# Perceiver block on one core: block-diagonal keys and probabilities for the self-attention matmuls

## The diff under test

The key features are copied out of PSUM into a block-diagonal array: for each of the 16 sequences a 128x128 block in which the 32 features of head a stand in the columns of head a, with zeros elsewhere. One matmul of 128 rows, 32 queries and 128 columns then gives the scores of a sequence for four heads, so that a burst has 16 matmuls. The transposed probabilities are spread in the same way (ACT writes the blocks of two sequences, DVE of the other two), and the attend burst also has 16 matmuls. GpSimd clears the four arrays once, in the transition from the cross attention. Scores alternate between banks 0 and 1 of `quad` and sums between banks 2 and 3. There is one `pr` buffer in place of two, `act_buf` shares its place with `pr_t`, and `logits` with `q_rt`.

The order of work changes too. The attend burst of group m comes three groups later instead of two, so that those of groups 1, 2 and 3 lie in `drain`. All four tiles of the next half are normalised ahead of the attention; tiles 2 and 3 go to rows of `v_tok` that are free by then, and not to `xh`. In `drain`, DVE and ACT take over the new order, the weight splits of ACT move behind the new copies, and some half splits on GpSimd change places. The first gate product is cut in two.

The core of the diff:

```diff
@@ -237,15 +236,17 @@
         last_rows = probs_t[:, 0, 0].rearrange("p g n -> p (g n)")
 
         with ExitStack() as small:
-            k_t, q_rt, pr, pr_t = [[sb(f"{name}{i}", [P, HALF], F32, small)[:] for i in range(2)]
-                                   for name in ("k_t", "q_rt", "pr", "pr_t")]
+            k_diag = [sb(f"k_diag{i}", [P, 16, P], F32, small) for i in range(2)]
+            pt_diag = [sb(f"pt_diag{i}", [P, 16, P], F32, small) for i in range(2)]
         h_s = split_pair("h_s", [P, 8, HALF])
         v_tok = [sb(f"v_tok{s}", [P, HT, D]) for s in range(HALVES)]
         xt_s = split_pair("xt_s", [P, KC, HALF])
-        act_buf = [sb(f"act_buf{i}", [P, HALF]) for i in range(2)]
-        sb("gap", [P, P])
+        pr_t = [sb(f"pr_t{i}", [P, HALF]) for i in range(2)]
+        act_buf = pr_t
+        pr = sb("pr", [P, HALF])
         xh = [sb(f"xh{i}", [P, D]) for i in range(2)]
-        logits = sb("logits", [NE, HALF])
+        q_rt = [sb(f"q_rt{i}", [P, HALF]) for i in range(2)]
+        logits = q_rt[0][0:NE, :]
         y = v_tok
 
         passed_pool, passed_dve, passed_sp = sem("passed_pool"), sem("passed_dve"), sem("passed_sp")
...
@@ -552,26 +561,33 @@
             chain.leave(TILES - 1)
 
             low_unit(0)
+            pool.wait_ge(q_now_ready, 2 * TILES)
+            for part in k_diag:
+                pool.memset(part[:], 0.0).then_inc(diag_zero, 1)
             low_heads(TILES - 1, 0)
+            for part in pt_diag:
+                pool.memset(part[:], 0.0).then_inc(diag_zero, 1)
             low_unit(1, (0,))
             power(0, 0, 0)
             power(0, 0, 1)
             low_unit(1, (1,))
             power(0, 0, 2)
+            low_unit(2, (0,))
             low_heads(TILES - 1, 1)
             power(0, 0, 3)
             power(0, 1, 0)
-            low_unit(2, (0,))
+            low_unit(2, (1,))
+            low_unit(3, (0,))
             power(0, 1, 1)
-            low_unit(2, (1,))
+            low_unit(3, (1,))
             power(0, 1, 2)
-            low_unit(3, (0,))
             power(0, 1, 3)
-            low_unit(3, (1,))
             pool.wait_ge(const_in, 64)
+            pool.wait_ge(diag_zero, 4)
             for t in range(HT):
                 add_bias(0, t)
-            low_unit(4)
+            low_unit(4, (0,))
+            low_unit(4, (1,))
             for t in range(HT):
                 add_bias(1, t)
             low_unit(5, (0,))
...
@@ -683,34 +702,55 @@
                 act.activation(v_tok[s][:, t, :], proj_out(use)[:], ACT.Copy
                                ).then_inc(p_free[PROJ_AT[use] % 2], 1)
 
-            def copy_feature(kind, to, layer, s, m):
-                use = (kind, layer, s, m)
+            def copy_keys(layer, s, m):
+                use, n = ("k", layer, s, m), 4 * ATTENTIONS.index((layer, s)) + m
                 act.wait_ge(*proj_full(use))
-                act.activation(to[m % 2], proj_out(use)[:], ACT.Copy).then_inc(p_free[PROJ_AT[use] % 2], 1)
+                if n == 0:
+                    act.wait_ge(diag_zero, 4)
+                for a in range(4):
+                    rows = slice(32 * a, 32 * a + 32)
+                    last = act.activation(k_diag[m % 2][rows, :, rows],
+                                          proj_out(use)[rows, :].rearrange("p (n j) -> p n j", j=SEQ), ACT.Copy)
+                last.then_inc(p_free[PROJ_AT[use] % 2], 1)
+
+            def copy_queries(layer, s, m):
+                use = ("q", layer, s, m)
+                act.wait_ge(*proj_full(use))
+                act.activation(q_rt[m % 2][:], proj_out(use)[:], ACT.Copy).then_inc(p_free[PROJ_AT[use] % 2], 1)
+
+            def diagonal(n):
+                act.wait_ge(pt_ready, n + 1)
+                for b in (0, 1):
+                    rows = slice(32 * b, 32 * b + 32)
+                    last = act.activation(pt_diag[n % 2][rows, :, rows],
+                                          pr_t[n % 2][rows].rearrange("p (n i) -> p n i", i=SEQ), ACT.Copy)
+                last.then_inc(diag_low, 1)
 
             def exp(n):
                 if n < 8:
-                    act.wait_ge(quad_free, QUAD_AT["sc", n] + 1)
+                    act.wait_ge(s_free, n + 1)
                 else:
                     act.wait_ge(shifted, n - 8 + 1)
-                act.activation(pr[n % 2], pr[n % 2], ACT.Exp, scale=SCALE).then_inc(exp_ready, 1)
+                act.activation(pr[:], pr[:], ACT.Exp, scale=SCALE).then_inc(exp_ready, 1)
 
             def high_attend(layer, s, m):
                 n = 4 * ATTENTIONS.index((layer, s)) + m
                 act.wait_ge(at_full, n + 1)
-                act.activation(heads_s[0][:, m, HALF * s:HALF * s + HALF].rearrange("p (t b i) -> p b t i", t=HT, b=4),
-                               quad[:, :, 0:P].rearrange("p b (t i) -> p b t i", t=HT), ACT.Copy).then_inc(at_hi, 1)
+                act.activation(heads_s[0][:, m, HALF * s:HALF * s + HALF], quad[:, 2 + n % 2, :], ACT.Copy
+                               ).then_inc(at_hi, 1)
 
             def attention(layer, s, units_here):
                 first_n = 4 * ATTENTIONS.index((layer, s))
                 for m in range(KC):
-                    copy_feature("k", k_t, layer, s, m)
+                    copy_keys(layer, s, m)
                     if m >= 1:
                         exp(first_n + m - 1)
-                    copy_feature("q", q_rt, layer, s, m)
-                    if m >= 2:
-                        high_attend(layer, s, m - 2)
-                    elif units_here is not None:
+                    if m >= 3:
+                        high_attend(layer, s, m - 3)
+                    copy_queries(layer, s, m)
+                    if m >= 1:
+                        diagonal(first_n + m - 1)
+                    if m < 2 and units_here is not None:
                         high_unit(units_here, (m,))
 
             def tanh(s, j):
...
@@ -828,18 +869,20 @@
                 n = 4 * ATTENTIONS.index((layer, s)) + 3
                 high_tile(nxt_stage, nxt_s, 0)
                 high_tile(nxt_stage, nxt_s, 1)
+                high_attend(layer, s, 1)
                 exp(n)
-                if ahead is not None:
-                    high_unit(ahead, (0,))
                 copy_tokens(nxt_stage, nxt_s, 0)
                 high_attend(layer, s, 2)
                 high_tile(nxt_stage, nxt_s, 2)
+                diagonal(n)
+                if ahead is not None:
+                    high_unit(ahead, (0,))
                 copy_tokens(nxt_stage, nxt_s, 1)
-                high_attend(layer, s, 3)
                 high_tile(nxt_stage, nxt_s, 3)
                 if ahead is not None:
                     high_unit(ahead, (1,))
                 copy_tokens(nxt_stage, nxt_s, 2)
+                high_attend(layer, s, 3)
                 copy_tokens(nxt_stage, nxt_s, 3)
                 high_unit(behind)
 
...
@@ -1036,28 +1085,27 @@
 
             def softmax(layer, s, m):
                 n = 4 * ATTENTIONS.index((layer, s)) + m
-                grid = quad[:, :, 0:P].rearrange("p a (t j) -> p a t j", t=HT)
-                to = pr[n % 2].rearrange("p (a t j) -> p a t j", a=4, t=HT)
-                flat = pr[n % 2].rearrange("p (n j) -> p n j", j=SEQ)
-                most = r_row_max[:].rearrange("p (a t) -> p a t", a=4)
+                grid = quad[:, n % 2, :].rearrange("p (n j) -> p n j", j=SEQ)
+                to = pr[:].rearrange("p (n j) -> p n j", j=SEQ)
+                most = r_row_max[:].unsqueeze(2).to_broadcast([P, 16, SEQ])
                 dve.wait_ge(sc_full, n + 1)
                 if layer == 0:
-                    chain_r.step(dve.tensor_reduce(most, grid, AX.X, ALU.max))
+                    chain_r.step(dve.tensor_reduce(r_row_max[:], grid, AX.X, ALU.max))
                     chain_r.wait()
-                    dve.tensor_tensor(to, grid, most.unsqueeze(3).to_broadcast([P, 4, HT, SEQ]), ALU.subtract
-                                      ).then_inc(quad_free, 1)
+                    wait(dve, pt_ready, n)
+                    dve.tensor_tensor(to, grid, most, ALU.subtract).then_inc(s_free, 1)
                 else:
-                    dve.tensor_tensor(to, grid, causal[:].unsqueeze(1).unsqueeze(1).to_broadcast([P, 4, HT, SEQ]), ALU.add
-                                      ).then_inc(quad_free, 1)
-                    dve.wait_ge(quad_free, QUAD_AT["sc", n] + 1)
-                    chain_r.step(dve.tensor_reduce(r_row_max[:], flat, AX.X, ALU.max))
+                    wait(dve, pt_ready, n)
+                    dve.tensor_tensor(to, grid, causal[:].unsqueeze(1).to_broadcast([P, 16, SEQ]), ALU.add
+                                      ).then_inc(s_free, 1)
+                    dve.wait_ge(s_free, n + 1)
+                    chain_r.step(dve.tensor_reduce(r_row_max[:], to, AX.X, ALU.max))
                     chain_r.wait()
```

(156 more changed lines are left out.)

20 lines of the change are left out of this document (13 added, 7 removed).

## The program it belongs to

```python
x = x + xattn(layernorm(x), ctx_768, mask, Wq, Wk, Wv, Wo)       # 257 context rows for each sequence
x = x + attn(layernorm(x), Wq, Wk, Wv, Wo, bo)                   # exp(s - max) / (sum + 1e-8)
x = x + ffn(layernorm(x), n1, qkv, o, n2, gate, up, down)        # causal attention, then a gated MLP
# s = einsum('bhtd,bhsd->bhts', q, k) / sqrt(32);  out = einsum('bhts,bhsd->bhtd', p, v) @ Wo
```

## The kernel as it stood

| | before |
|---|---|
| time, median of 3 runs | 875.82 us (875.66 to 878.15) |
| profiled execution, its own time | 874.9 us |
| its span | 873.1 us |
| PE busy | 829.0 us (95%) |
| DVE busy | 416.1 us (48%) |
| ACT busy | 291.7 us (33%) |
| POOL busy | 313.1 us (36%) |
| TensorE share of the chain that ended last | 88% |

### One profiled run, no edit

The page is one execution under the profiler, slowest core; times in us unless marked ns, Lnnn a source line. Parts: engine busy times, 40 slices in busy tenths (PEclk is TensorE's granted clock), DMA queues, the critical chain, the costliest instruction groups (busy, mean ns, idle before and its releaser), DMA issues.

```text
span 873.1 us, 24423 instructions
## 1 busy us (share of the span) xinstructions
PE 829.0 (95%) x10486; PEld 656.6 (75%) x10486; DVE 416.1 (48%) x920; ACT 291.7 (33%) x628; POOL 313.1 (36%) x200
## 2 busy tenths in 40 slices
PE   5989899999999999999989998998997999999998
PEld 4867677777777777777767876876875778888886
DVE  5534344444444444437536536546557762535141
ACT  4213333333333333344323223233123342425240
POOL 2522544444444444424361301420502482444420
PEclk9999999999999999999999998998999999999999
DMA  7203111111111111141220100210101232343301
GB/s 273 73 4 90 46 46 45 45 45 45 45 45 45 46 47 47 46 147 50 67 80 5 49 3 27 74 51 4 49 3 29 71 121 73 97 144 94 100 1 48
DMA packets 21939, 52.80 MB, mean 60 GB/s; under 512 B 3056, under 2 KB 9328, under 8 KB 21744
## 3 DMA queue, kind: packets, MB, share of 16 engines
q1 hardware_dynamic: 21872, 51.79, 18.5%
HBM read 49.61 MB, written 2.16 MB: 59 GB/s over the span
## 4 chain that ended last, share of the span: by engine, by line
PE 88%; DVE 6%; issue 2%; POOL 2%; ACT 1%; DMA 1%; SPq 0%; POOLq 0%; DVEq 0%; ACTq 0%
PE proj L136 22%; PE proj L138 20%; PE proj L137 20%; PE quad L136 4%; PE quad L138 4%; PE quad L137 4%; PE quad L1491 2%; PE quad L1426 2%; PE quad L1377 2%; PE quad L1504 2%; PE tr L1409 2%; PE quad L1409 2%; PE tr L1454 1%; DMA res<-in_ctx_main 1%; DVE xh L1027 1%
## 5 line engine op out<-in xcount | busy, mean ns | idle before, releaser
L489 POOL TENSOR_TENSOR unit_lo<-raw,unit_hi 128x1024 fp32r<-128x1024 f32 x50 | 122.1, 2451 | 244.8 <-ACT unit_hi L671 244.8
L136 PE MATMUL proj<-unit_hi 128*128 128x512 f32 x384 | 158.1, 412 | 5.8 <-DVE unit_lo L1182 3.6
L138 PE MATMUL proj<-unit_hi,unit_lo 128*128 128x512 f32 x384 | 151.5, 394 | 0.0
L137 PE MATMUL proj<-unit_lo,unit_hi 128*128 128x512 f32 x384 | 150.9, 393 | 0.0
L136 PE MATMUL proj<-xt_s_hi,unit_hi 128*128 128x512 f32 x256 | 103.8, 405 | 6.4 <-POOL unit_lo L489 3.6
L138 PE MATMUL proj<-xt_s_hi,unit_lo 128*128 128x512 f32 x256 | 101.8, 398 | 0.0
L137 PE MATMUL proj<-xt_s_lo,unit_hi 128*128 128x512 f32 x256 | 101.6, 397 | 0.0
L136 PEld LDWEIGHTS proj<-unit_hi 128*128 128x128 f32 x384 | 72.8, 190 | 33.1 <-issue 15.1
L138 PEld LDWEIGHTS proj<-unit_hi,unit_lo 128*128 128x128 f32 x384 | 72.8, 190 | 16.2
L137 PEld LDWEIGHTS proj<-unit_lo,unit_hi 128*128 128x128 f32 x384 | 73.1, 190 | 13.4
L633 ACT ACTIVATE probs<-probs,exp_bias 128x257 f32<-128x257 f32 x128 | 63.5, 499 | 31.6 <-DVE exp_bias L925 31.6
(11 more groups left out here) (178 smaller groups left out, 1435.1 us busy)
## 6 DMA issues: line engine op xcount, KB each, us to landing
raw<-in_units SPq DMA_DIRECT2D x50, 512.0 KB, 3.6
res<-in_ctx_main SPq DMA_DIRECT2D x16, 768.0 KB, 4.3
x_raw<-in_x SPq DMA_DIRECT2D x8, 256.0 KB, 5.3
v_last_now<-vlast_scratch SPq DMA_DIRECT2D x64, 32.0 KB, 1.7
res<-in_x SPq DMA_DIRECT2D x2, 1024.0 KB, 6.1
out<-res SPq DMA_DIRECT2D x8, 256.0 KB, 2.8
mask_raw<-in_mask SPq DMA_DIRECT2D x16, 64.2 KB, 4.0
raw<-in_wq SPq DMA_DIRECT2D x1, 1024.0 KB, 10.7
```

The costliest lines, as they stand in the source:

```text
L136: pe.matmul(out, left[0], right[0], start=first, stop=False)
L137: pe.matmul(out, left[0], right[1], start=False, stop=False)
L138: return pe.matmul(out, left[1], right[0], start=False, stop=last)
L489: pool.tensor_tensor(lo[:, at, :], unit_raw[v], hi[:, at, :].bitcast(F32), ALU.subtract).then_inc(unit_ready, 1)
```

## A guess before measuring

The prediction took TensorE to bound the four self-attention stages, with the score and attend bursts in its chain. Its terms, -13 -5 -6 -2 +5 +3, summed to -18 us, giving 858 us, range 843 to 873.

## Timing with the edit

The kernel now needs 2.4% less time.

The changed kernel takes 854.12 us (median of 4 runs, 853.65 to 856.94) and the kernel before, run beside it, 875.74 us: a ratio of 0.9761, 95% interval 0.9725 to 0.9796, so 21.6 us less. The profiled execution took 853.65 us, with a span of 851.4 us.

What follows compares the result with a forecast made beforehand.

Steps and rivals of the forecast that it cites:

- issue waits in the bursts: TensorE in self-attention: a quarter of the instructions should end most of the 5.8 and 3.3 us of issue waits, -6 us.
- TensorE time of the 32 bursts: Self-attention score and attend bursts: 0.95 us each instead of 1.36 us with wider matmuls, -13 us over 32.
- time lost at half clock in the attentions: Matmuls after a wait take 0.43 us in place of 0.23 us; shorter gaps return clock, -2 us.
- weight splits and clears on GpSimd: GpSimd: the clears and its delayed weight splits were allowed +3 us, without a profile row.
- bank wait between bursts: Third score burst of each of four attentions: separate banks end about 1.4 us behind an eviction and a subtraction, -5 us.
- new waits on ACT and DVE: ACT gets five more instructions per burst pair, some 3 us; +5 us allowed for new waits.
- a way to 888 us: Strongest slower case: bursts cost 1.30 us, ACT stalls TensorE 2 us in each of 16 head groups; slower had chance 0.11.

## Afterwards

### Why the prediction was right in its total and wrong in several of its terms

The changed kernel took 854.1 us, 21.6 us less than before. Forecast were 858 us, between 843 and 873 us, by a sum of six terms. The direction and the size held, but the closeness is in part luck: gains that nobody had forecast, of placement and of GpSimd's order, stood in for terms that were sized too large.

No single cause carries the result; the largest is the wider matmuls. By the trace they shortened the bursts (the runs of matmuls for the scores, or for the sums, of four heads) by 7.2 us and ended 9.1 us of issue waits inside them; the copies that spread the keys and probabilities stand behind much of 10.4 us of new waits. With each wide matmul cut into four again and all else kept, the kernel took 877.9 us, so that nothing of the gain was left. With the same small matmuls and the bursts set apart, it took 859.2 us, so that 16 of the 21.6 us are to be had without wide matmuls. That run too has a shift of the arrays by 64 bytes and another order of the weight splits, which are worth some 3 to 6 us each.

An issue wait is idle time of TensorE for which the view of waits names no releaser.

| part | forecast | measured | by |
|---|---|---|---|
| issue waits in the bursts | -6 | -9.1 | 9.1 us before, none after |
| TensorE time of the 32 bursts | -13 | -7.2 | busy time 43.2 to 36.0 us |
| placement of the arrays, 64 bytes | none | -3.0 to -5.9 | 857.1 us without the array beside 854.1 us; the kernel before with the array alone 869.2 us beside 875.0 us |
| time lost at half clock in the attentions | -2 | about -4.7 | granted clock by window, which is given to 0.01 |
| weight splits and clears on GpSimd | +3 | -3.6 | a wait of 3.6 us that is gone |
| bank wait between bursts | -5 | -2.7 | the wait on `heads_s_lo` ahead of the scores |
| new waits on ACT and DVE | +5 | +10.4 | 5.3 us by name, and 5.1 us of issue waits that end behind an ACT copy or a DVE split |

These add up to between -19.9 and -22.8 us; the difference from -21.6 us lies in smaller waits, and the parts overlap a little (a burst at half clock counts in two rows).

**The bursts: right sign, too large.** The forecast took 0.95 us for a burst of 16 matmuls of 128 columns, between 0.77 us (a rate from the cross attention's 257-column scores) and 1.30 us (one from its 32-column attend), and set it against 1.36 us of busy time. By the same measure, busy time, it is 1.12 us. In the chain of waits, where the old burst took 1.22 us, the new one took 1.01 us, and 0.87 us directly behind another burst. The rate for 257 columns did not carry down to 128.

**The bank wait: mis-read.** The forecast counted an eviction and a subtraction, 1.4 us, as idle ahead of the third score burst in each of four attentions. The wait stands ahead of the fourth, and two groups of transposes between the attend and these scores covered half of it; the idle time in the waits was 2.7 us in all. A chain piece is not idle time of the engine that waits.

**The issue waits: right sign, sized too small.** The forecast let four times fewer matmuls end most of 9.1 us of issue waits, 6 us; they ended all of it. That is not seen in the total of the view, which still has 5.1 us, but these are other waits: each ends 0.1 us behind a copy of ACT or a split of DVE that the next burst or product reads. What the forecast did not see is how much the new order needs the wider matmuls. With each cut into four, and the bursts side by side as the change has them, the kernel was slower than before by a factor of 1.0040 (1.0019 to 1.0061), with 21 us of issue waits. With the same small matmuls and the bursts a product apart it had 8.0 us of such waits. So the changed kernel is 5 us faster than small matmuls apart, and 24 us faster than small matmuls in its own order; wide matmuls with the bursts apart were not run.

**The clock: under-sized.** In the windows, twice the missing clock share times the length of a stretch gives its time at half clock: 20.6 us in the four attentions before, 11.2 us after. Half of the difference, 4.7 us, is an estimate of the TensorE time lost by it. The second attention shows it best: clock 0.94 before and 1.00 after, and 9.4 us shorter. Where the waits in front of a product went, the stretch of matmuls at 0.43 us in place of 0.23 us went too.

**GpSimd: wrong sign.** The forecast feared the four clears and the splits behind them, +3 us. The clears ran before 395 us, where TensorE did not wait for them, and weight splits on GpSimd and ACT had moved ahead of other work, so that the first query product no longer waited 3.6 us. With the old order of the splits put back into the changed kernel it took 858.7 us, with a wait of 3.7 us at that product.

**The placement: missed.** The change also carries an unused array of 64 bytes in each partition, ahead of the arrays of the attentions and the MLP. Added alone to the kernel before it gave 0.9933 of the time (0.9909 to 0.9957). Matmuls that read a shifted array (`xt_s`) as moving operand start every 227 ns and not 233 ns; with the array taken out of the changed kernel, 233 ns came back. The MLP, whose matmuls the change leaves as they were, shortened by 3.0 us.

**The new waits: right cause, half the size.** The price in ACT's work was right: its busy time in the first three attentions rose from about 15.6 to 27.3 us each, 2.9 us for each group of four heads, where the forecast had 3 us. What this cost TensorE was not. Its waits on `xt_s_lo`, `heads_s_lo` and `k_diag` came to 5.3 us, close to the 5 us forecast, but the 5.1 us of issue waits that end behind a copy or a split belong here too, two of them (2.8 us) ahead of scores that wait for the copy of the queries. In the last attention, where DVE is busiest (41 us of 57), nearly nothing was gained (57.70 to 57.40 us).

The forecast also named a way to 888 us, bursts at 1.30 us and 2 us of stall in each of 16 groups. With the other terms as forecast this adds up to about 896 us and not 888 us, and neither part came: a burst cost 1.12 us, and all new waits together 10.4 us.

Still open: what the profile leaves unnamed in the issue waits (with small matmuls each ends 2.2 to 2.8 us behind the start of a 16 KiB packet of instructions, which points to the instruction fetch); whether the wide matmuls with the bursts apart would be faster still; what the separate banks and the rows normalised ahead are worth alone; and which byte boundary the placement needs. The last three were not tried.

### What to carry to other kernels

Compare a stage that the change does not touch, matmul by matmul, before crediting a gain to the idea of the change: here the MLP, 3.0 us shorter with the same matmuls, gave away a placement effect that is worth 3 to 6 us of the 21.6 us. Price an order of work together with the instruction count: with small matmuls, two bursts in a row cost 13 us of issue waits that the same bursts apart did not. A wait's price is the idle time in the view of waits, not the length of the pieces in the chain. And "issue" is not one cause: look at what ended just before each such wait, and at the packets of the instruction queue, before comparing totals.

### What the runs showed of the hardware

- A shift of the arrays by 64 bytes changed the steady interval of float32r matmuls with 512 moving columns, where the moving operand lies in a shifted array, from 233 to 227 ns, at the same granted clock of 1.00, in both directions and in two kernels. With the activations `h_s` as weights, a down product went from 2.75 to 2.72 us for 12 matmuls.
- Bursts of 128 records of 32 columns took 1.22 to 1.23 us with 32x32 tiles and with 128x32 tiles alike; 32 records of 128 columns took 0.87 to 1.01 us, not a quarter. The number of records weighs more in what happens around a burst: waits of 1.7 to 2.6 us each when two bursts of 128 records meet.
- With bursts of 128 records, each of 25 issue waits of 0.3 us or more in three kernels ended 2.2 to 2.8 us behind the start of a 16 KiB packet of the instruction queue.
